# A model block with a top-k attention stage: barrier behind the top-k taken out, bias and spectra work moved

### What is the reference?

```python
x = x + L0_xattn(layernorm(x), ctx, ...)      # 16 heads, 77 keys, softmax; out @ Wo.T + bo
x = x + L0_ffn(layernorm(x), ...)             # 8 experts, top 2, gated, + b1 per expert
x = x + L1_xattn(layernorm(x), ctx, ...)      # below
x = x + L1_ffn(layernorm(x), ...)             # top 1 expert with a capacity

def L1_xattn(x_text, x_vision, ...):
    scores = einsum('bthd,bghd->bhtg', Q, K) / sqrt(32)          # 4 heads, 77 keys
    topv, topi = top_k(scores, 32); probs = softmax(topv)
    attn_mean = zeros.at[topi].set(probs).mean(heads)
    c_t = einsum('btg,bgd->btd', attn_mean, V) * text_mask
    x = layernorm(x_text, g_norm_in, b_norm_in)
    scale, shift = split(c_t @ W_film_in + b_film_in)
    x = x * (1 + mod_gate * scale) + mod_gate * shift
    y = irfft(rfft(x, 2048) * rfft(K_s4d, 2048))[:1024] + x * D_skip
    y = y * (1 + mod_gate * scale_out) + mod_gate * shift_out
    xt = x_text + y
    h = gelu(layernorm(xt, g_ffn, b_ffn) @ W1 + b1) @ W2 + b2
    return layernorm(xt + h, g_norm_out, b_norm_out)
```

### Which lines change?

- Behind stage C there is no barrier. Semaphore waits take its place in stage D.
- Batch 0's eight spectra (PE, copied out by ACT) are done in steps 10 to 15 of the top-k loop, two each in the last two. DVE starts the first product inside the last step, before the last weights; batch 1's folds come after `second_block(0, 0)`.
- The 32 one-column matmuls of `b1_folded` are split in three: two pieces in the last steps of the loop, one ahead of batch 1's spectra.
- The copies of the kernel spectrum's Nyquist rows go from DVE after the loop to POOL in steps 12 and 13.
- The closing bias (`rows[:, BNO]` to X) goes from POOL in stage E to POOL in each tile of stage C.
- Stage A: `bo` is added by PE, in a bf16 matmul of three split rows ahead of each projection, in place of 16 POOL adds. POOL takes the half sums of unit S before the product of unit S-1, with two `hsum` buffers. `split_bias` runs at units 5, 7, 10 in place of 17, 21, 25.
- The input table `c_erow` is shifted by one row for the new row of `b1r`.

```diff
@@ -150,7 +150,7 @@
         PT, OT = ra.take(2, NCH, BLK), ra.take(2, BLK)
         mxA, smA, nmr = ra.take(PBUF, HG), ra.take(PBUF, HG), ra.take(2 * TB)
         H2 = S2 // 2
-        hsum = ra.take(HG, H2 + 1)
+        hsum0 = ra.take(HG, H2 + 1)
         kvT = OT.rearrange("p g n -> p (g n)")[:, 0:4 * NB * S2].rearrange("p (a b n) -> p a b n", a=2, b=2)
 
         w1all = Region(ARENA - KD * NE * 2 * HID0).take(KD, NE, 2 * HID0)
...
@@ -217,6 +218,7 @@
 
         b1s = [kp[:, 8 * i:8 * i + 8, :].rearrange("p a b -> p (a b)") for i in range(2)]
         kpf = kp[:].rearrange("p a b -> p (a b)")
+        hsum = (hsum0, kpf[:, 16 * P:16 * P + HG * (H2 + 1)].rearrange("p (h k) -> p h k", h=HG))
         tmpD = kpf[:, 0:2 * 4 * D].rearrange("p (i m n) -> p i m n", i=2, m=4)
         Yt = kpf[:, 0:TB * D].rearrange("p (t n) -> p t n", t=TB)
         oE = kpf[:, TB * D:(TB + 2) * D].rearrange("p (t n) -> p t n", t=2)
...
@@ -367,8 +369,9 @@
 
             sp.wait_ge(s["b1_zero"], 1)
             for i in range(3):
-                load(sp, b1s[0][32 * i:32 * i + NE, :], d["b1e"], "b1_in")
-            for i, name in enumerate(("L0_xattn_bo", "L0_ffn_bo", "L1_xattn_g_norm_in", "L1_xattn_b_norm_in",
+                load(sp, b1s[0][32 * i + 1:32 * i + 1 + NE, :], d["b1e"], "b1_in")
+                load(sp, b1s[0][32 * i:32 * i + 1, 0:D], d["L0_xattn_bo"].rearrange("(o d) -> o d", o=1), "b1_in")
+            for i, name in enumerate(("L0_ffn_bo", "L1_xattn_g_norm_in", "L1_xattn_b_norm_in",
                                       "L1_xattn_g_norm_out", "L1_xattn_b_norm_out", "L1_xattn_b2",
                                       "L1_xattn_D_skip", "L1_ffn_b_expert")):
                 load(sp, rows[:, i, :], prow(name), "rows_in")
...
@@ -421,7 +424,7 @@
                 for j in range(4):
                     sp.dma_start(scr_k.rearrange("(a b) n -> a b n", b=R)[:, :, j * NS:(j + 1) * NS],
                                  KT[32 * j:32 * j + 32, :, :]).then_inc(s["k_out"], 16)
-                sp.wait_ge(s["xbA"], 2 * NT)
+                sp.wait_ge(s["xbA"], NT)
                 for i in range(2):
                     sp.wait_ge(s[f"gs{i}"], 16 * ((ST + 1 - i) // 2))
 
...
@@ -449,8 +452,8 @@
                 sp.wait_ge(s["ks_ps"], 8)
                 load(sp, w1, chunked("L1_xattn_W1", KD), "w2_in")
                 load(sp, w2, chunked("L1_xattn_W2", HID1 // P), "w2_in")
-                stage_end("sync", sp)
             if "D" in stages:
+                sp.wait_ge(s["xin_ready"], NT)
                 load(sp, FI, d["c_dfti"].rearrange("p (a b) -> p a b", b=P), "dfx_in")
             if "F" in stages:
                 for t in range(NT):
...
@@ -548,11 +551,13 @@
 
             def project(j, pair):
 
+                pe.wait_ge(s["b1r_ready"], 3)
                 pe.wait_ge(s["oT_sb"], 2 * j + 2)
                 for t in (2 * pair, 2 * pair + 1):
+                    o = ps[:, 6 + pair, (t % 2) * D:(t % 2) * D + D]
+                    mm(o, borow[:].broadcast_to([BROWS, P]), b1r[:, 0:D], True, False)
                     for g in range(2):
-                        ins = mm(ps[:, 6 + pair, (t % 2) * D:(t % 2) * D + D], OT[:, g, t * P:(t + 1) * P], wo0[:, g, :],
-                                 g == 0, g == 1)
+                        ins = mm(o, OT[:, g, t * P:(t + 1) * P], wo0[:, g, :], False, g == 1)
                 ins.then_inc(s["oA_ps"], 1)
 
             def turn_zB(i, pair, at):
...
@@ -803,6 +808,18 @@
                         ins = mm(bank(2 + n % 2, SW), uT[:, n % 2, k, :], wqk[:, k, n // TB, :], False, k == KD - 1)
                     ins.then_inc(s["sC_ps"], 1)
 
+                def b1_folded(first, end):
+
+                    if first == 0:
+                        pe.wait_ge(s["wE_in"], 16 * 3)
+                        pe.wait_ge(s["w2_in"], 32)
+                        pe.wait_ge(s["uT_sb"], NT)
+                    for f in range(first, end):
+                        for k in range(KD):
+                            ins = mm(ps[:, 0, f:f + 1], w1[:, k, f * P:(f + 1) * P], gb_ffn[:, 1, k:k + 1], k == 0, k == 1)
+                    if end == HID1 // P:
+                        ins.then_inc(s["b1p_ps"], 1)
+
                 turn_u(0)
                 turn_u(1)
                 scores(0)
@@ -811,6 +828,13 @@
                         turn_u(step + 2)
                     if step + 1 < NT:
                         scores(step + 1)
+                    if step in (NT - 2, NT - 1):
+
+                        for i in (2 * step - 2 * NT + 8, 2 * step - 2 * NT + 9):
+                            pe.wait_ge(s["xf_sb"], i if i == 4 else i - 1)
+                            spectrum(i // 2, i % 2, (5, 1)[i % 2])
+                    if step == NT:
+                        b1_folded(2, 4)
                     if step >= 1:
 
                         n = step - 1
...
@@ -841,6 +865,8 @@
                             pe.wait_ge(s["sd_ready"], 2)
                             pe.wait_ge(s["xf_sb"], i)
                         spectrum(i // 2, i % 2, 5)
+                    if step == NT - 1:
+                        b1_folded(0, 2)
                     if step >= 1:
 
                         n = step - 1
@@ -849,18 +875,7 @@
                             pe.wait_ge(s["film_sb"], n - 1)
                         mm(bank(6 + n % 2), AT[0:BIAS_ROW + 1, n * P:(n + 1) * P], VW[0:BIAS_ROW + 1, n // TB, 0, :], True, True)\
                             .then_inc(s["film_ps"], 1)
-                pe.wait_ge(s["xf_sb"], 7)
-                spectrum(3, 1, 5)
-                stage_end("tensor", pe)
             if "D" in stages:
-
-                def b1_folded():
-                    pe.wait_ge(s["wE_in"], 16 * 3)
-                    pe.wait_ge(s["w2_in"], 32)
-                    for f in range(HID1 // P):
-                        for k in range(KD):
-                            ins = mm(ps[:, 5, f:f + 1], w1[:, k, f * P:(f + 1) * P], gb_ffn[:, 1, k:k + 1], k == 0, k == 1)
-                    ins.then_inc(s["b1p_ps"], 1)
 
                 def inverse(b):
 
...
@@ -869,7 +884,7 @@
                         pe.wait_ge(s["unfolded"], 4)
                     else:
                         pe.wait_ge(s["dfx_in"], 32)
-                        pe.wait_ge(s["b1p_sb"], 1)
+                        pe.wait_ge(s["AT_sb"], NT)
                     for ri in range(2):
                         pe.wait_ge(s["yf_ready"], 2 * b + ri + 1)
                         for q in range(2):
@@ -890,12 +905,17 @@
                                  VW[0:BIAS_ROW + 1, n // TB, 1, :], True, True)
                     ins.then_inc(s["fo_ps"], 1)
 
-                b1_folded()
+                b1_folded(4, 8)
+                pe.wait_ge(s["xf_sb"], 8)
+                pe.wait_ge(s["sC_read"], NT)
                 for i, (m, ri) in enumerate(S_ORDER):
                     pe.wait_ge(s["sd_ready"], 3 + i // 4)
+                    if i == 3:
+                        pe.wait_ge(s["b1p_sb"], 1)
                     if i >= 4:
                         pe.wait_ge(s["xf_sb"], 8 + i - 3)
-                    spectrum(m, ri, i % 4)
+                    spectrum(m, ri, (i + 1) % 4)
+                pe.wait_ge(s["film_sb"], NT)
                 film_pair(0)
                 pe.wait_ge(s["xf_sb"], 16)
                 inverse(0)
...
@@ -1194,9 +1214,9 @@
                     a.activation(Sc[:, n % 2, :], bank(2 + n % 2, SW), ACT.Copy, scale=1.0 / math.sqrt(DH1))\
                         .then_inc(s["sC_read"], 1)
 
-                def put_spectrum(i):
+                def put_spectrum(i, at=5):
                     a.wait_ge(s["xf_ps"], i + 1)
-                    copy(XS0[:, i // 2, i % 2, :, :].rearrange("p j n -> p (j n)"), bank(5)).then_inc(s["xf_sb"], 1)
+                    copy(XS0[:, i // 2, i % 2, :, :].rearrange("p j n -> p (j n)"), bank(at)).then_inc(s["xf_sb"], 1)
 
                 put_uT(0)
                 put_uT(1)
@@ -1220,6 +1240,9 @@
                             put_scores(n + 1)
                         if n + 2 < NT:
                             put_uT(n + 2)
+                        else:
+                            put_spectrum(2 * n - 2 * NT + 8)
+                            put_spectrum(2 * n - 2 * NT + 9, 1)
                         for h in range(H1):
                             a.wait_ge(s["top_full"], 4 * n + h + 1)
                             a.activation(topx[:, n % 2, h, :], top[:, n % 2, h, :], ACT.Exp, bias=smC[:, n % 2, 3, h:h + 1],
...
@@ -1332,11 +1357,6 @@
                     ln_rstd(p, own, 4, TB + 4 * j, "lnB_stats", j + 1, "lnB_rstd")
                 else:
                     ln_shift(TB + 4 * j, "lnB_stats", j + 1, "lnB_rstd")
-
-            def bias_A(T):
-
-                p.wait_ge(s["zA_ready"], T + 1)
-                p.tensor_tensor(X[:, T, :], X[:, T, :], rows[:, BO0, :], ALU.add).then_inc(s["xbA"], 1)
 
             rstd_A(0)
             rstd_A(1)
...
@@ -1348,35 +1368,27 @@
```

(116 more changed lines are left out.)

### Where does the old version spend its time?

The page is one execution under the profiler, slowest core; times in us unless marked ns, Lnnn a source line. Parts: engine busy times, 40 slices in busy tenths (PEclk is TensorE's granted clock), DMA queues, the critical chain, the costliest instruction groups (busy, mean ns, idle before and its releaser), DMA issues.

```text
span 802.7 us, 10821 instructions
## 1 busy us (share of the span) xinstructions
PE 668.8 (83%) x3380; PEld 376.3 (47%) x3380; DVE 553.8 (69%) x1694; ACT 311.6 (39%) x686; POOL 402.4 (50%) x466
## 2 busy tenths in 40 slices
PE   4879878718899898999898699875967999899971
PEld 3435435514445454545486344324423655557651
DVE  4778886393993947572587999994964994825266
ACT  2566545302828373732122577781202220031110
POOL 3789857024988787872203467975900211202120
PEclk9999999657999999999899799897996999999986
DMA  8940001111222122224790000201000000000003
GB/s 219 374 125 1 1 23 48 52 53 66 67 79 93 63 83 74 83 87 122 284 358 1 1 2 6 100 2 52 1 0 0 2 0 1 0 1 0 1 0 105
DMA packets 33087, 52.77 MB, mean 66 GB/s; under 512 B 8718, under 2 KB 21582, under 8 KB 32776
## 3 DMA queue, kind: packets, MB, share of 16 engines
q1 hardware_dynamic: 28040, 36.75, 13.8%
q0 software_dynamic: 4992, 15.34, 5.6%
HBM read 36.61 MB, written 15.47 MB: 65 GB/s over the span
## 4 chain that ended last, share of the span: by engine, by line
PE 42%; DVE 32%; POOL 9%; ACT 7%; issue 5%; DMA 3%; POOLq 1%; SPq 0%; DVEq 0%; ACTq 0%
PE ps L470 38%; DVE arena L1531 6%; DVE arena L2033 5%; DVE arena L2023 3%; DVE kp L1531 3%; POOL arena L1355 3%; POOL arena L1361 2%; ACT L1148 1%; DVE arena L1634 1%; DVE arena L1883 1%; ACT arena L991 1%; PE ps L776 1%; DVE X L1537 1%; ACT L1162 1%; DMA arena<-scr_g 1%
## 5 line engine op out<-in xcount | busy, mean ns | idle before, releaser
L470 PE MATMUL ps<-arena 64*32 64x32 f32 (+10 forms) x2344 | 483.7, 395 | 29.6 <-DVE arena L1820 8.7
L470 PEld LDWEIGHTS ps<-arena 64*32 64x32 f32 (+7 forms) x2344 | 227.4, 152 | 217.3 <-issue 157.7
L991 ACT ACTIVATE arena<-ps 128x512 f32<-128x512 f32 (+4 forms) x252 | 120.7, 492 | 247.4 <-PE ps L470 115.2
L331 POOL TENSOR_SCALAR rstd<-mv 128x1 f32<-128x1 f32 (+2 forms) x30 | 13.8, 458 | 225.7 <-DVE mv L325 161.8
L1883 DVE TENSOR_TENSOR arena<-ps,arena 128x512 f32<-128x512 f32 x39 | 26.9, 690 | 74.2 <-ACT arena L1148 72.4
L1404 POOL DMA_INDIRECT scr_g<-arena,destU x39 | 49.5, 1270 | 34.9 <-DVE arena L1883 25.7
L1395 POOL DMA_INDIRECT arena<-scr_z,idsU x39 | 49.1, 1260 | 22.6 <-PE ps L706 10.7
L1148 ACT ACTIVATE arena<-ps 128x512 f32<-128x512 f32 x39 | 23.3, 598 | 82.8 <-PE ps L470 82.6
L2033 DVE MATCH_REPLACE8 arena<-arena 128x77 f32<-128x77 f32 x256 | 54.1, 222 | 0.0
L1288 ACT ACTIVATE arena<-ps,b1p 128x512 f32<-128x512 f32 x32 | 22.0, 687 | 74.6 <-PE ps L470 74.6
L1355 POOL TENSOR_TENSOR arena<-arena 128x616 f32<-128x616 f32 x32 | 40.3, 1258 | 20.8 <-DVE arena L1636 19.3
(11 more groups left out here) (207 smaller groups left out, 1008.9 us busy)
## 6 DMA issues: line engine op xcount, KB each, us to landing
arena<-in_w1t SPq DMA_DIRECT2D x8, 1024.0 KB, 14.0
arena<-scr_g SPq DMA_DIRECT2D x8, 1024.0 KB, 8.2
X<-in_x SPq DMA_DIRECT2D x2, 1024.0 KB, 6.3
scr_z<-arena SPq DMA_DIRECT2D x4, 512.0 KB, 2.9
arena<-in_c_dftf SPq DMA_DIRECT2D x1, 2048.0 KB, 15.6
arena<-in_L_xattn_W SPq DMA_DIRECT2D x2, 1024.0 KB, 6.3
out<-X SPq DMA_DIRECT2D x16, 128.0 KB, 1.8
scr_k<-arena SPq DMA_DIRECT2D x4, 256.0 KB, 4.6
```

Source lines behind the costliest of these rows:

```text
L470: return pe.matmul(o, l, r, start=first, stop=final)
L991: return a.activation(o, i, ACT.Copy)
```

### How fast was the old version?

| | before |
|---|---|
| median of 3 runs | 807.37 us (803.51 to 812.75) |
| the profiled execution: its time, its span | 804.53 us, 802.7 us |
| granted TensorE clock, mean | 0.920 |
| PE busy | 668.8 us (83%) |
| DVE busy | 553.8 us (69%) |
| POOL busy | 402.4 us (50%) |
| ACT busy | 311.6 us (39%) |
| chain that ended last | PE 42%, DVE 32%, POOL 9%, ACT 7%, issue 5% |

### What happened to the run time?

Run time went down by 1.1%.

The changed kernel takes 798.77 us in the median of four runs (797.27 to 799.13), the kernel before 807.41 us (803.51 to 812.75). The ratio is 0.9886, 95% interval 0.9849 to 0.9922: faster by 1.1%, where 2.4% was forecast. The span of the profiled execution is 796.8 us (before: 802.7 us).

What follows compares the result with a forecast made beforehand. Stage D was to be bound by PE instead of DVE, and stage A's gain to be capped by PE at 89%. The sum was 807.4 - 13.5 - 6 = 788 us, range 778 to 799.

Steps and rivals of the forecast that it cites:

- the load that the forecast had added: Top-k stage, POOL: four bias adds at about 0.75 us, two Nyquist copies at about 1.7 us, 6.4 us in all.
- The other side that the forecast named: Top-k stage: POOL saturated, DVE stalls 16 x 1 us, nothing won in stage A, about 811 us; slower given 0.03.
- the forecast's own terms: Whole kernel: 807.4 before, 13.5 us gained at the top-k end and stage D; rival's stalls 16 x 1 us.
- the barrier: End of top-k stage: 7.23 us wait in POOL's drain at the barrier, claimed removed.
- the bias matmuls ahead of the spectra: Stage D, PE: 32 bias matmuls until 562.1; 7 us of them ahead of the spectra claimed removed.
- the slow products: Stage D, DVE: products take 1.7 us beside POOL's closing bias, 1.2 us after it stops; slowness claimed removed.
- PE then is last: Stage D: DVE needs about 28 us from 540; PE becomes last and ends at 583 to 586.
- some 15 us were counted before POOL's delay: Stage D: end at 583 to 586 instead of 597.9, gain 12 to 15 us, allowing for POOL's loss.
- the 24 + 7 us that the forecast counted: Stage D, PE: 24 us of spectra, film and first inverse half after batch 1's folds, then 7 us.
- Six us were taken: Stage A: gain of 6 us from new POOL order and 16 fewer bias adds.
- the chain of POOL and DVE in each unit: Stage A: POOL's normalise (1.26 us) and half sums, then DVE's total, stand in one cycle.
- a bound by PE: Stage A: PE at 89% allows at most 11% of some 107 us, less 16 new matmuls.

### Why was the prediction wrong: the top-k stage paid back two thirds of stage D's gain?

The forecast was 788 us (778 to 799) from 807.4. Measured were 798.8 us: just inside the range and in the forecast direction, but 8.6 us of gain where 19.4 were forecast.

**Main cause, and the step that failed.** The forecast let the last tile's attention come 1 to 3 us later through work moved to POOL. From the first to the last tile it took 104.0 us instead of 94.0: 10.0 us. The forecast had counted POOL's load only, and put at nothing what ACT's order, PE's clock and DVE's products do to the last tiles. 3.6 of the 10.0 us had come by tile 14, the last but one; 6.4 fell on the last tile. Three things did it:

- The 16 closing bias adds in the tiles. With them put back behind the stage it took 99.7 us: 4.3 us less. They push POOL's work of each tile to where DVE scales the weights: that small DVE operation took 0.60, 0.96, 0.96 and 0.51 us in tiles 11 to 14 and 0.22 to 0.23 before, and DVE waited once 1.1 us for POOL's attention of two tiles ago.
- ACT's order. In the last two tiles ACT copied two spectra before the exponentials of the top-k values, and the spectra stood on PE behind a film matmul that waits for ACT's previous tile. So each tile went DVE, ACT, PE, ACT: the last exponentials began at 545.15. With the copies behind the exponentials the stretch took 100.7 us: 3.3 us less. About half of that is PE's clock: PE stood still for 2.39 us ahead of the last spectra, the granted clock was 0.57 to 0.58 in the four us behind it, and ten records took 6.16 us; in the other order they took 4.56 us at 1.00.
- DVE's products beside POOL's last tile. The four POOL operations that make the attention took 5.8 us, and 2.31 us without a product beside them; 2.6 us of this lie before the start of the fourth, where the stretch ends. Taken away alone it gave only 0.9 us, because PE's ten records took 7.79 us there (clock 0.50) and the exponentials came 1.7 us later. So this share is read from the lengths of the operations and not shown by the stretch.

With all three undone, and also one spectrum a step and the Nyquist rows back on DVE, the stretch took 93.2 us. The Nyquist copies on POOL, half of the load that the forecast had added, cost nothing that shows: with the adds away and the copies kept, tiles 9 to 13 came as early as before.

The other side that the forecast named, POOL saturated and DVE held up by 1 us at each of 16 tiles, did not come in this form: up to tile 9 the delay is 0.4 us. (Its price, by the forecast's own terms 807.4 - 13.5 + 16, is 810 us and not 811.)

**Stage D: right.** The forecast said that the barrier, the bias matmuls ahead of the spectra and the slow products go, and that PE then is last. From the last attention to the last unfolding it took 40.2 us instead of 54.7, 14.5 us less, where some 15 us were counted before POOL's delay, and the chain shows PE without a gap from 559.69 for 32.38 us. The kernel before, changed step by step, gives the shares: 4.9 us without the barrier (49.8), 7.6 us more with the closing bias adds spread over stage E (42.2), 2.9 us more with half of the bias matmuls inside the top-k loop (39.3). That is as short as in the changed kernel, with neither two spectra a step nor a product inside the last tile: these two moves, which cost in the top-k stage, bought nothing in D that shows. The barrier's share was POOL's drain: with the barrier kept and only that drain replaced by waits the time fell from 807.9 to 801.4 us, as much as without a barrier (802.0 us). That the adds slowed the products was right too: with POOL still, a product takes 1.22 us and not 1.63 to 1.75.

PE's last run was 1.4 us longer than the 24 + 7 us that the forecast counted. The granted clock stood at 0.50 (1.2 GHz) from 549 to 565, over PE's standstill from 549.4 to 553.1 and the small matmuls behind it, and the first eight records of batch 1's spectra took 6.61 us, where eight take 3.7 us at the mean rate of the kernel before (52 records in 23.96 us). The kernel before had 0.50 up to about 565 too, but most of that was over its bias matmuls; only the first 3 us of its spectra fell in it.

**Stage A: size nearly right, content not.** Six us were taken, from freeing POOL and breaking the chain of POOL and DVE in each unit. It gave 5.1 us in the profile, 3.4 to 5.1 over the changed kernel's variants. The forecast saw only a bound by PE. In fact POOL's new order alone (half sums of the next unit first) gives 7.7 us with POOL's 16 bias adds still there (100.2 us for the 32 units), and splitting the bias rows at units 5, 7 and 10, which the matmul on PE needs, takes 4.3 us back (104.5 us): a split falls on DVE just ahead of the scale of tiles 8 to 11 and another runs beside its power step on POOL, which takes 1.98 us in place of 1.04. That step was not in the sum.

**The sum as measured:** -5.1 (stage A), +10.0 (top-k), -14.5 (D), -0.1 (rest), and +3.8 in the two stretches around stage A make -5.9 us, the difference of the two profiled executions. Those two stretches scatter by 1.9 and 3.5 us among kernels that have before's code there. The medians differ by 8.6, as before's profiled execution was 2.9 us below its median.

Which port DVE and POOL meet at no run here shows. The Trainium skill, "SBUF — State Buffer", section "Who interferes with whom", says that a DVE instruction with two SBUF inputs contends with a GpSimd instruction that reads SBUF. By its single rule the shared port pair is an exclusive lock. The traces agree in that both engines' two-input operations lengthen when they overlap (POOL's from 0.32 to 1.18 us, DVE's from 1.22 to 1.74 us).

### What carries over to other kernels?

An engine with idle time in the average may have none in the few steps where a moved operation lands (POOL was busy 50% of the span and could not take one 0.73 us add a tile), and an in-order engine that copies for one stream holds up the other: write down the order on each engine in the last steps, not only its load. Take moved work one piece at a time on the chip: here three edits in its direction (no barrier with its drain of POOL, half sums first, the bias adds away from DVE's products) gave 20 us, 22 with half of the bias matmuls moved as well, and the changed kernel with all its moves 9. Two engines that slow each other belong in different stretches; if one of them is off the path, put its work where the other one rests or is not last.

### What did the runs show of the hardware that was not expected?

- POOL's drain at the end of a stage took 6.2 us when POOL was the last to arrive: the folds followed its last operation by 6.5 us with it, by 0.3 us with a wait on its own semaphores in its place.
- A small POOL operation beside wide DVE products lengthened by 0.8 to 0.9 us at each size seen here: 128 x 77 took 1.18 us instead of 0.32, 128 x 308 took 1.54 instead of 0.70, and a 128 x 4 power 1.98 instead of 1.04.
- It goes the other way too: a DVE scale of 128 x 4 took 0.96 us instead of 0.23 beside a POOL product of 128 x 308 (0.83 us), and ended with it.
- A short standstill of PE can cost more behind it than in itself. Where PE had stood still for 2.39 us ahead of ten records, the granted clock was 0.50 to 0.58 and they took 7.79 and 6.16 us; where it had stood still for 1.33 us, the clock was 1.00 and they took 4.56 us.
